# First attention of a four-layer kernel: float32r operands in two 64-row tiles, the first unit projected directly, units unrolled

## The chip, the cores and the metric

The kernel runs on one core of one Trainium2 chip. The metric is the device time of the whole program in microseconds, the median of several runs. The engines are TensorE (PE for matmuls, PEld for weight loads), VectorE (DVE), ScalarE (ACT), GpSimd (POOL) and SyncE (SP), which here issues every DMA.

## The reference

Four layers follow each other on 2048 tokens (2 sequences of 1024) of 128 features: an attention, a mixture of eight experts, a second attention with a Taylor feature map, and a gated feed-forward. Each adds to x what it makes of the normalised x. The change touches the first attention alone:

```python
def _L0_attn_ref(x, Wq, Wk, Wv):            # x: (2, 1024, 128), 16 heads of 8
    scale = 1.0 / np.sqrt(DK)
    q = (x @ Wq.T).reshape(B, S, NH, DK).transpose(0, 2, 1, 3)
    k = x @ Wk.T                            # one key and one value head for all
    v = x @ Wv.T
    dist = jnp.einsum('bhqd,bkd->bhqk', q, k) * scale
    dist = jax.nn.softmax(dist, axis=-1)
    att = jnp.einsum('bhqk,bkd->bhqd', dist, v)
    return att.transpose(0, 2, 1, 3).reshape(B, S, DIM_V)
x = x + _L0_attn_ref(_layernorm(x), L0_attn_Wq, L0_attn_Wk, L0_attn_Wv)
```

## The kernel before

`first_attention` works in 16 units: 4 chunks of 512 queries times 4 groups of 4 heads. A head has only 8 features, so full precision is bought with rows: queries and keys are cut into three bfloat16 parts, and the nine products of parts are stacked into 72 rows of one matmul. Three more rows carry the negated row maximum, in three parts, so that the score matmul itself subtracts it. `k_op` holds the stacked keys, `q_op` (in `arena`) the stacked queries.

Each unit needs two passes over the keys. In the first (`maximum`, L360), for each of 16 items (4 query tiles times 4 heads) two matmuls fill one of two pair banks with 128 x 1024 scores, and VectorE takes their row maximum (`reduce`, L594). In the second (`scores`, L373), for each of 8 key tiles and each of 4 heads one matmul makes 128 x 512 transposed scores, with the maximum already subtracted, in one of two banks (head modulo 2). ScalarE exponentiates them (L519), and four fp32 matmuls in four column strips of 32 (`values`, L380, eight instructions) accumulate probabilities times values. A column of ones in the values gives the softmax's sum. At the end of a unit ScalarE copies the result out (L532), TensorE transposes it (`outputs`, L404), and VectorE divides and adds to x (`add_result`).

TensorE's program is written out by hand and runs in order. For key tile kt of unit u it is: scores of head 0, both halves of one maximum item, scores of head 1, the values of key tile kt-1, scores of head 2, half a maximum item, scores of head 3, the other half. The maxima belong to later units: `EARLY` = 4 of a unit's 16 items are made two units ahead. Scores of a head wait until the exponential of the head that last used their bank has been read; values wait for the four exponentials of their key tile; the first scores of a unit wait for the unit's maximum rows (`s_ndma`).

The maximum rows go round through four engines. VectorE negates the 16 maxima (L601), GpSimd cuts them into three parts (four instructions), TensorE transposes them (L390), ScalarE copies them to SBUF (L526), and SP writes them by DMA into rows 72 to 74 of `q_op` (`rows`, L727).

The query rows are also placed by DMA. One matmul projects a chunk's queries for all heads, ScalarE, VectorE and GpSimd split them into three parts, and SP issues nine copies of 128 KB each (`copies`, L723), each from 128 partitions into 8 partitions of `q_op`, in rows of 1 KB. SP issues the copies of chunks 0, 1 and 2, then the maximum rows of unit 0, then the copies of chunk 3, then the rows of the other units in a loop, and last the loads of the first experts' weights. All of this and the projections of keys, queries and values stand ahead of the first unit; 20 maximum items do too. GpSimd first fills the arena's lower rows with zeros (L673).

Units 1 to 14 run in hardware loops. In the last unit the next layer's normalisation (L91, L78, L102) is woven in, and GpSimd splits the first experts' weights (L172 to L178) at the same time.

Of the kernel before, what the change touches and what calls it, by code (L numbers as in the profile page):

```python
# [181 lines left out]
def build(nc, x_in, wq0, wk0, wv0, marks0, rw, rb, gate_w, up_w, down_w, wqk1, wv1, wo1, g1, wg2, wu2, wd2, out):  # L182
    ctx = ExitStack()
    with ctx:
# [3 lines left out]
        def sem(name):  # L188
# [7 lines left out]
            "parts": sb("parts", [P, 4, 3, CH], BF16),  # L196
        }
        x, xnT = b["x"], b["xnT"]
        ident, ident16 = b["ident"], sb("ident16", [P, P], BF16)
# [6 lines left out]

        arena = sb("arena", [STACK, UNITS * HG * CH], BF16)

# [33 lines left out]
        def router_products(pe, tiles):  # L242
# [3 lines left out]
            for t in tiles:  # L246
# [4 lines left out]
        first_attention(nc, ctx, sb_first, sem, b, norms, norm_banks, banks, pair_banks, arena, split,  # L251
                        router_products, w_up, s_exp_w, s_gu, probs, work, ident16,
                        s_x, s_w0, x_dram, wq0, wk0, wv0, marks0,
# [9 lines left out]

        y_sb = sb("y_sb", [P, PAIRS + 1, SEQ])
# [7 lines left out]
def first_attention(nc, ctx, sb, sem, b, norms, norm_banks, banks, pair_banks, arena, split_ops, router_products, w_up,  # L272
                    s_exp_w, s_gu, probs, work, ident16,
                    s_x, s_w0, x_dram, wq0, wk0, wv0, marks0, later_loads):

    x, xnT, ident = b["x"], b["xnT"], b["ident"]

    q_op = arena[:, :].rearrange("r (u h n) -> r u h n", u=UNITS, h=HG)
    q_rows = arena[:, :].rearrange("r (c m) -> r c m", c=CHUNKS)
    k_op = sb("k_op", [STACK, TOKENS], BF16)  # L280
    v_op = sb("v_op", [P, TILES, 32])
    wq_sb, wk_sb, wv_sb = sb("wq0_sb", [P, P]), sb("wk0_sb", [P, STACK]), sb("wv0_sb", [P, DH0])


    k_marks = sb("k_marks", [STACK, 3])
    q_parts = b["parts"]
    k_high, k_middle = (sb(f"k_{n}", [STACK, CH], BF16) for n in ("high", "middle"))
    q_rest = work[:, 0:CH]
    k_rest = work[0:STACK, CH:2 * CH]
    tops = sb("tops", [P, UNITS, TPC, HG])  # L290
    zero = sb("zero", [P, TPC, HG])
    neg, neg_rest = sb("neg", [P, TPC, HG]), sb("neg_rest", [P, TPC, HG])
    neg_parts = sb("neg_parts", [P, TPC, 3, HG], BF16)
    neg_t = sb("neg_t", [3 * HG, CH], BF16)
# [5 lines left out]
    s_zeroed, s_const = sem("s_zeroed"), sem("s_const")  # L300
    s_qproj, s_qhi, s_qrest, s_qmid, s_qlo = (sem(f"s_q_{n}") for n in ("proj", "hi", "rest", "mid", "lo"))
    s_kproj, s_khi, s_krest, s_kmid, s_k = (sem(f"s_k_{n}") for n in ("proj", "hi", "rest", "mid", "op"))
    s_copied = [sem("s_copied0"), sem("s_copied1")]
    COPIES = 16 * len(PRODUCTS0)
    s_vproj, s_v = sem("s_vproj"), sem("s_v")

    s_mx, s_red = sem("s_mx"), sem("s_red")  # L310
    s_neg, s_nhi, s_nrest, s_nmid, s_nparts = (sem(f"s_n_{n}") for n in ("neg", "hi", "rest", "mid", "parts"))
# [3 lines left out]
    neg_bank = banks[3][:, :].bitcast(BF16)  # L315


    with nc.Block() as block:
        MAXES = TPC * HG


        PROJECT_K, PROJECT_Q = 3, 6


        NORM_TURNS, NORM_RSTDS = (3, 4, 6), (1, 2, 5)
        K_HIGH, Q_HIGH, K_MIDDLE = 5, 9, 11
        EARLY = 4
        EXPS = HG * KT

        def score_bank(u, h):  # L330

            if isinstance(u, int) and u == UNITS - 1 and h >= 2:
                return pair_banks[h - 2][:, 1, :]
            return banks[h % 2][:, :]

        @block.tensor
        def _(pe):
            def project_k(c):

                pe.wait_ge(norm.done, c + 1)  # L340
                if c:
                    pe.wait_ge(s_krest, c)
                nc.tensor.matmul(banks[3][0:STACK, :], wk_sb[:], xnT[:, CH * c:CH * (c + 1)],
                                 start=True, stop=True).then_inc(s_kproj, 1)

            def project_q_v(c):
                if c:
                    pe.wait_ge(s_qrest, c)
                nc.tensor.matmul(banks[2][:, :], wq_sb[:], xnT[:, CH * c:CH * (c + 1)], start=True, stop=True).then_inc(s_qproj, 1)
                for k in range(TPC):  # L350
                    mm = nc.tensor.matmul(banks[c % 2][:, DH0 * k:DH0 * (k + 1)],
                                          xnT[:, CH * c + P * k:CH * c + P * (k + 1)], wv_sb[:], start=True, stop=True)
                mm.then_inc(s_vproj, 1)

            def maximum(u, i, half, bt):

                t, h = i // HG, i % HG
                if half == 0 and not (isinstance(u, int) and u == 0 and i < 2):
                    pe.wait_ge(s_red, u * MAXES + i - 1)
                mm = nc.tensor.matmul(pair_banks[i % 2][:, half, :], q_op[:, u, h, P * t:P * (t + 1)],  # L360
                                      k_op[:, bt * SEQ + half * CH:bt * SEQ + (half + 1) * CH], start=True, stop=True)
                if half:
                    mm.then_inc(s_mx, 1)

            def scores(u, kt, h, bt):

                if isinstance(u, int) and u == UNITS - 1 and (kt or h >= 2):

                    if kt:
                        pe.wait_ge(s_exp, u * EXPS + HG * (kt - 1) + h + 1)  # L370
                elif not (isinstance(u, int) and u == 0 and kt == 0 and h < 2):
                    pe.wait_ge(s_exp, u * EXPS + HG * kt + h - 1)
                nc.tensor.matmul(score_bank(u, h), k_op[:, bt * SEQ + P * kt:bt * SEQ + P * (kt + 1)],  # L373
                                 q_op[:, u, h, :], start=True, stop=True).then_inc(s_sc, 1)

            def values(u, kt, bt):

                pe.wait_ge(s_exp, u * EXPS + HG * (kt + 1))
                for h in range(HG):
                    mm = nc.tensor.matmul(banks[2][32 * h:32 * h + 32, :], v_op[:, bt * KT + kt, :],  # L380
                                          probs[:, 2 * (kt % 2) + h // 2, h % 2, :], start=(kt == 0), stop=(kt == KT - 1))
                mm.then_inc(s_pv, 1)

            def negated(u):

                pe.wait_ge(s_nparts, u + 1)
                if not (isinstance(u, int) and u <= 1):
                    pe.wait_ge(s_added, u - 1)
                for t in range(TPC):
                    mm = nc.tensor.transpose(neg_bank[0:3 * HG, P * t:P * (t + 1)],  # L390
                                             neg_parts[:, t, :, :].rearrange("p n h -> p (n h)"), ident16[:])
                mm.then_inc(s_nt, 1)

            def outputs(u, final=False):

                pe.wait_ge(s_pvcopy, u + 1)


                if final:
                    pe.wait_ge(s_added, u)  # L400
                else:
                    pe.wait_ge(s_ncopied, u + 2)
# [4 lines left out]
            def unit(u, bt, bt_1, bt_2, first=False):  # L407

                u_is_last = isinstance(u, int) and u == UNITS - 1
                if u_is_last:  # L410
                    pe.wait_ge(s_red, UNITS * MAXES)
                last_bt = bt - 1 if isinstance(u, int) and u == UNITS // 2 else bt

                def part_of_maximum(kt, n):
                    i = EARLY + 2 * kt + n // 2
                    if i < MAXES and bt_1 is not None:
                        maximum(u + 1, i, n % 2, bt_1)
                    elif i >= MAXES and bt_2 is not None:
                        maximum(u + 2, i - MAXES, n % 2, bt_2)

                for kt in range(KT):
                    if kt == 0:
                        pe.wait_ge(s_ndma, 16 * (u + 1))
                    for h in range(HG):
                        scores(u, kt, h, bt)


                        for n in ((0, 1), (), (2,), (3,))[h]:
                            part_of_maximum(kt, n)
                        if h == 1:  # L430
                            if kt:
                                if kt == 1 and not first:
                                    pe.wait_ge(s_pvcopy, u)
                                values(u, kt - 1, bt)
                            elif not first:
                                values(u - 1, KT - 1, last_bt)
                    if kt == 2 and not first:
                        outputs(u - 1)
                    if kt == 6 and bt_1 is not None:
                        negated(u + 1)  # L440

                    if u_is_last and kt in NORM_TURNS:
                        next_norm.tensor(pe, NORM_TURNS.index(kt), norm_banks)

            half = UNITS // 2
# [3 lines left out]
            pe.wait_ge(s_w0, 64)  # L449
            for c in range(2):  # L450
                project_k(c)
# [1062 lines left out]
```

## Time and profile before

| what | value |
|---|---|
| median of 3 runs | 1082.28 us (1082.17 to 1083.49) |
| profiled execution | 1080.62 us, span 1078.6 us, mean granted clock 0.941 |
| PE busy, PEld busy | 975.4 us (90%), 434.2 us (40%) |
| DVE, ACT, POOL busy | 666.3, 596.6, 93.8 us |
| first scores of unit 0, 1, 6 | 78.85, 106.46, 232.28 us from the span's start |
| last exponential of the first attention | ends at 484.4 us |

The page's busy shares are averages over stages with different limits. PE's busy time counts matmuls whose ends are modelled, so that a busy PE can still be waiting between them. In a timeline each row is one instruction, or several of a kind in a row ("x4"), with its start, its length, and in brackets the idle time of its engine before it and what ended that.

### The profile page before, as it was taken

To read this page: it belongs to the slowest core of one execution; us is meant where nothing else is said; L and a number is where in the kernel's file an instruction comes from. 1 tells how busy PE (TensorE), PEld (TensorE's weight loads), DVE (VectorE), ACT (ScalarE), POOL (GpSimd) and SP (SyncE) were. 2 spreads that over 40 slices of the span, in tenths; PEclk is the share of its full clock that TensorE was granted. 3 is DMA by queue.
4 is the path that set the end of the run, shared out by engine and by line. 5 is a ranking of instruction groups with operands and counts; after the bars stand their busy time and mean duration, and the time that the engine had idled before them with its cause. 6 is when DMAs were issued, how large, how long until landed. Compare 5 with 4: busy or idle time off the path is not lost. (4 is left out here: it accounts for less than half of the span.)

```text
span 1078.6 us, 17107 instructions
## 1 busy us (share of the span) xinstructions
PE 975.4 (90%) x5144; PEld 434.2 (40%) x5144; DVE 666.3 (62%) x1146; ACT 596.6 (55%) x1016; POOL 93.8 (9%) x147
## 2 busy tenths in 40 slices
PE   3459999999999999978999995799899899989998
PEld 2202222222222222226888882233233363333386
DVE  6467787777878778665655573355456456545533
ACT  3116777777777777773222233467567527656631
POOL 5100000000000000030131302000000000000000
PEclk9658999999999999988999995799899899989999
DMA  2553000000000000012010107523242222400001
GB/s 57 61 65 38 1 0 0 0 1 2 1 1 0 1 0 1 2 30 67 16 29 15 29 1 87 65 32 45 33 49 32 32 32 33 55 7 0 0 1 40
DMA packets 31412, 25.91 MB, mean 24 GB/s; under 512 B 3536, under 2 KB 31120, under 8 KB 31376
## 3 DMA queue, kind: packets, MB, share of 16 engines
q1 hardware_dynamic: 31376, 25.44, 16.2%
q8 instruction: 22, 0.36, 0.1%
q14 instruction: 14, 0.11, 0.1%
HBM read 6.88 MB, written 1.05 MB: 7 GB/s over the span
## 5 line engine op out<-in xcount | busy, mean ns | idle before, releaser
L594 DVE TENSOR_REDUCE tops<-pair 128x1024 f32 (+1 forms) x256 | 303.8, 1220 | 80.5 <-PE pair L360 79.6
L519 ACT ACTIVATE probs<-bank 128x512 f32<-128x512 f32 x496 | 277.0, 596 | 101.3 <-PE bank L373 96.3
L1225 ACT ACTIVATE probs<-pair 128x1024 f32<-128x1024 f32 x192 | 151.2, 812 | 107.3 <-PE pair L1105 106.8
L373 PE MATMUL bank<-arena,k_op 96*128 (+1 forms) x496 | 191.5, 390 | 12.5 <-DMA arena<-neg_t 6.8
L360 PE MATMUL pair<-k_op,arena 96*128 96x512 bf16 x512 | 179.7, 397 | 20.2 <-DVE tops L594 10.4
L1121 PE MATMUL bank<-probs,v_sb 128*64 128x512 f32 (+3 forms) x768 | 169.5, 522 | 0.0
L380 PE MATMUL bank<-probs,v_op 128*32 128x512 f32 x1024 | 138.2, 612 | 3.6 <-ACT probs L519 2.4
L373 PEld LDWEIGHTS bank<-arena,k_op 96*128 96x128 bf16 x496 | 48.1, 97 | 193.0 <-ACT probs L519 144.2
L1317 DVE TENSOR_SCALAR probs<-probs 128x1024 f32<-128x1024 f32 (+3 forms) x160 | 86.4, 540 | 39.3 <-ACT probs L1225 37.7
L1105 PE MATMUL pair<-arena 96*128 (+4 forms) x384 | 98.6, 340 | 6.9 <-DMA arena<-parts 6.4
L798 PE MATMUL pair<-x_parts,w_parts 128*128 128x512 f32 x384 | 98.8, 407 | 4.1 <-DVE work L881 2.5
L853 ACT ACTIVATE work<-pair 128x512 f32<-128x512 f32 x64 | 38.1, 598 | 104.9 <-PE pair L798 104.9
L1312 DVE SCALAR_TENSOR_TENSOR probs<-probs,w_down 128x256 f32<-128x256 f32 x128 | 53.9, 421 | 60.2 <-ACT probs L1225 58.1
L798 PEld LDWEIGHTS pair<-x_parts,w_parts 128*128 128x128 f32 x384 | 71.2, 192 | 18.6 <-DVE work L881 2.9
L360 PEld LDWEIGHTS pair<-k_op,arena 96*128 (+1 forms) x512 | 45.6, 100 | 63.9 <-DVE tops L594 22.4
L881 DVE TENSOR_TENSOR work<-work,pair 128x512 f32<-128x512 f32 x64 | 43.6, 685 | 41.3 <-ACT work L853 41.3
L1105 PEld LDWEIGHTS pair<-arena 96*128 (+1 forms) x384 | 29.2, 100 | 97.5 <-issue 82.3
L1121 PEld LDWEIGHTS bank<-probs,v_sb 128*64 128x64 f32 x768 | 38.9, 137 | 63.8 <-issue 45.5
L809 PEld LDWEIGHTS bank<-w_down,work 128*128 128x128 f32 x512 | 62.1, 192 | 2.8 <-issue 0.4
L809 PE MATMUL bank<-w_down,work 128*128 128x128 f32 x512 | 62.3, 275 | 0.0
L1094 PE MATMUL bank<-wv_sb,xnT 128*128 (+1 forms) x256 | 41.8, 312 | 19.3 <-DMA arena<-parts 18.0
L1094 PEld LDWEIGHTS bank<-wv_sb,xnT 128*128 128x128 f32 x256 | 35.5, 214 | 38.7 <-issue 32.0
(139 smaller groups left out, 743.4 us busy)
## 6 DMA issues: line engine op xcount, KB each, us to landing
arena<-parts SPq DMA_DIRECT2D x132, 128.0 KB, 4.6
x<-x_in SPq DMA_DIRECT2D x4, 256.0 KB, 3.2
w_up<-gate_w SPq DMA_DIRECT2D x8, 128.0 KB, 2.0
w_up<-up_w SPq DMA_DIRECT2D x8, 128.0 KB, 2.2
w_down<-down_w SPq DMA_DIRECT2D x8, 128.0 KB, 2.2
out<-x SPq DMA_DIRECT2D x4, 256.0 KB, 2.3
w_down<-wqk SPq DMA_DIRECT2D x12, 64.0 KB, 4.6
wv_sb<-wv SPq DMA_DIRECT2D x1, 512.0 KB, 3.9
```

What stands on the lines that cost most here:

```text
L360: mm = nc.tensor.matmul(pair_banks[i % 2][:, half, :], q_op[:, u, h, P * t:P * (t + 1)], k_op[:, bt * SEQ + half * CH:bt * SEQ + (half + 1 ...
L373: nc.tensor.matmul(score_bank(u, h), k_op[:, bt * SEQ + P * kt:bt * SEQ + P * (kt + 1)], q_op[:, u, h, :], start=True, stop=True).then_inc ...
L380: mm = nc.tensor.matmul(banks[2][32 * h:32 * h + 32, :], v_op[:, bt * KT + kt, :], probs[:, 2 * (kt % 2) + h // 2, h % 2, :], start=(kt == ...
L519: nc.scalar.activation(probs[:, 2 * (kt % 2) + h // 2, h % 2, :], score_bank(u, h), ACT.Exp, scale=SCALE0).then_inc(s_exp, 1)
L594: nc.vector.tensor_reduce(tops[:, u, i // HG, i % HG:i % HG + 1], pair_banks[i % 2][:, :, :], axis=AX.XY, op=ALU.max).then_inc(s_red, 1)
L798: mm = nc.tensor.matmul(pair_banks[f][:, m, :], split.w[:, slot, wp, DFF0 * m + P * f:DFF0 * m + P * (f + 1)], split.x[:, xp, CH * c:CH * ...
L809: mm = nc.tensor.matmul(banks[c % 2][:, P * t:P * (t + 1)], hidden[:, c % 2, f, P * t:P * (t + 1)], w_down[:, slot, f, :], start=(f == 0), ...
L1094: mm = nc.tensor.matmul(banks[2][:, P * k:P * (k + 1)], xnT[:, col:col + P], wv_sb[:, bass.ds((g - PAIRS * bt) * P, P)], start=True, stop= ...
L1105: mm = nc.tensor.matmul(pair_banks[i % 2][:, h, q0:CH], qk_op[:, 1, head, P * kt:P * (kt + 1)], qk_op[:, 0, head, CH * c + q0:CH * (c + 1) ...
L1121: mm = nc.tensor.matmul(banks[c][DV1 * h:DV1 * (h + 1), q0:CH], v_sb[:, kt, DV1 * h:DV1 * (h + 1)], probs[:, i % 4, h, q0:CH], start=(kt = ...
L1225: nc.scalar.activation(probs[:, i % 4, :, q0:CH], pair_banks[i % 2][:, :, q0:CH], ACT.Square, bias=1.0, scale=0.25).then_inc(s_square, 1)
L1317: mm = nc.vector.tensor_scalar(tile[:, :, q0:CH], tile[:, :, q0:CH], 1.0, None, ALU.add)
```

## The change

Only the first attention is rewritten.

- Operands become float32r in two parts, high and low, and only three products of parts are kept. Each stands twice (`PRODUCTS0` has six entries, 48 rows), the scale is halved, and two mark rows carry the negated maximum as high and low: 50 rows of a tile of 64. Heads 0 and 1 of a group lie in partitions 0 to 63, heads 2 and 3 in 64 to 127, so that scores and maxima, in their new order, alternate between two row tiles of TensorE.
- In a key tile the order is scores 0, half an item, scores 1, the other half, values, scores 2, half, scores 3, half. `EARLY` becomes 8.
- Unit 0's query rows are not copied by DMA: two matmuls with a stacked weight (`wq0_first`) project them straight into place. Later units' rows come through 12 copies of 128 KB per chunk, each from 64 partitions into 8, in rows of 2 KB.
- Only chunks 0 and 1 are normalised, only keys 0 and 1, queries 0 and values of sequence 0 are projected ahead of unit 0. The rest is done inside units 0 to 5, by two tables (`MIDDLE`: at key tile 3; `END`: at key tile 7).
- SP's order becomes: copies of chunk 0, rows of unit 0, the experts' loads, and then per unit its rows, with the copies of chunk 1 ahead of the rows of unit 1, and those of chunks 2 and 3 ahead of the rows of unit 6. A unit's mark rows are two DMAs instead of one.
- GpSimd negates and splits the maxima itself (two instructions, no VectorE step), and no longer writes zeros. All 16 units are unrolled.

```diff
+ROWS, SLOTS = 64, 2
-PRODUCTS0 = [(n // 3, n % 3) for n in range(9)]
+PRODUCTS0 = [(0, 0), (0, 1), (1, 0), (0, 0), (0, 1), (1, 0)]
+COPIES0 = 2
+MARKS = 2
+KROWS = MROW + MARKS
...
+    q_op = sb("q_op", [P, UNITS, SLOTS, CH], F32R)
+    q_first = sb("q_first", [P, SLOTS, CH], F32R)
+    q_parts = sb("q_parts", [P, 2, 2, CH], F32R)
+    k_op = sb("k_op", [P, TOKENS], F32R)
...
+    EARLY = 8
+    ITEM_HEADS = (2, 0, 3, 1)
+    NORM_UNIT = {0: 2, 1: 3}
+    MIDDLE = {0: ("query", 1), 1: ("turn", 2), 2: ("turn", 3), 3: ("key", 2), 4: ("value", 1), 5: ("query", 3)}
+    END = {3: ("key", 3), 4: ("query", 2)}
+    def row_tile(h, rows):
+        return slice(ROWS * (h // SLOTS), ROWS * (h // SLOTS) + rows)
+    def query_rows(u, h, rows):
+        return (q_first[row_tile(h, rows), h % SLOTS, :] if u == 0 else q_op[row_tile(h, rows), u, h % SLOTS, :])
...
+            def maximum(n, half):
+                u, t, h = item(n)
+                if half == 0:
+                    if u == 0:
+                        pe.wait_ge(s_first, SLOTS)
+                    else:
+                        pe.wait_ge(s_copied[u // GROUPS], COPIES)
+                    pe.wait_ge(s_k, CHUNKS if u >= UNITS // 2 else 2)
+                    if n >= 2:
+                        pe.wait_ge(s_red, n - 1)
+                mm = nc.tensor.matmul(pair_banks[n % 2][:, half, :], query_rows(u, h, MROW)[:, P * t:P * (t + 1)],
+                                      k_op[row_tile(h, MROW), first_key:first_key + CH], start=True, stop=True)
...
+                for kt in range(KT):
+                    if kt == 0:
+                        pe.wait_ge(s_ndma, NDMA * (u + 1))
+                    scores(u, kt, 0)
+                    part_of_maximum(kt, 0)
+                    scores(u, kt, 1)
+                    part_of_maximum(kt, 1)
+                    last_values(kt)
+                    scores(u, kt, 2)
+                    part_of_maximum(kt, 2)
+                    scores(u, kt, 3)
+                    part_of_maximum(kt, 3)
+                    if kt == 1 and u:
                         outputs(u - 1)
+                    if kt == 3 and u in MIDDLE:
+                        if u:
+                            pe.wait_ge(s_ratio, u)
+                        perform(MIDDLE[u])
+                    if kt == 5 and not last:
+                        if u in MIDDLE:
+                            consumed(MIDDLE[u])
+                        elif u:
+                            pe.wait_ge(s_ratio, u)
                         negated(u + 1)
+                    if kt == 7 and u in END:
+                        pe.wait_ge(s_ncopied, u + 2)
+                        perform(END[u])
...
+            project_k(0, banks[3])
+            project_first(0, banks[2])
+            project_k(1, banks[0])
+            pe.wait_ge(s_k, 1)
+            project_first(1, banks[3])
+            pe.wait_ge(s_first, 1)
+            project_q(0, banks[2])
+            project_v(0, banks[1])
+            for n in range(MAXES + 2):
+                for half in range(2):
+                    maximum(n, half)
             negated(0)
+            for n in range(MAXES + 2, MAXES + EARLY):
+                for half in range(2):
+                    maximum(n, half)
...
+            def step(u):                                   # VectorE
+                for k in range(MAXES):
+                    n = MAXES * (u + 1) + EARLY + k
+                    if n < UNITS * MAXES:
+                        reduce(n)
+                    if k == 2 and u - 1 in END:
+                        perform(END[u - 1])
+                    if k == 5 and u:
+                        add_result(u - 1)
+                    if k == 10 and u in MIDDLE:
+                        perform(MIDDLE[u])
...
             def copies(c):                                 # SyncE
-                sp.wait_ge(s_zeroed, c + 1)
                 sp.wait_ge(s_qlo, c + 1)
+                for r in range(P // ROWS):
+                    for n, (part, _) in enumerate(PRODUCTS0):
+                        first = ROWS * r + DH0 * n
+                        sp.dma_start(q_op[first:first + DH0, GROUPS * c:GROUPS * (c + 1), :, :].rearrange("d u s n -> d (u s n)").bitcast(F32),
+                                     q_parts[ROWS * r:ROWS * (r + 1), c % 2, part, :].bitcast(F32)).then_inc(s_copied[c], 16)
             def rows(u):
                 sp.wait_ge(s_ncopied, u + 1)
+                for n in range(MARKS):
+                    target = q_first[MROW + n:P:ROWS, :, :] if u == 0 else q_op[MROW + n:P:ROWS, u, :, :]
+                    sp.dma_start(target.bitcast(F32), neg_t[HG * n:HG * (n + 1), :].bitcast(F32)).then_inc(s_ndma, 16)
...
             copies(0)
-            copies(1)
-            copies(2)
             rows(0)
-            copies(3)
-            with sp.Fori(1, UNITS) as u:
-                rows(u)
-            sp.wait_ge(s_ndma, 16 * UNITS)
             for dst, src, signal in later_loads:
                 sp.dma_start(dst, src).then_inc(signal, 16)
+            for u in range(1, UNITS):
+                if u == 1:
+                    copies(1)
+                if u == 6:
+                    copies(2)
+                    copies(3)
+                rows(u)
```

## Rows read from the trace of the kernel before

**Rows 1.** Busy time in units 1 to 5 (engines, then PEclk, DMA share, GB/s).

```profile
106.10:231.60 125.50, 122.68 (x680) 35.16 (x680) 99.38 (x100) 93.01 (x171) 4.40 (x20) 1.00 0.00 1
```

**Rows 2.** Timeline: unit 0's first values, then a steady tile (start, length, instruction).

```profile
84.10 1.94 PE L380 MATMUL bank<-probs,v_op 128*32 128x512 f32 x8
...
121.32 2.32 ACT L519 ACTIVATE probs<-bank 128x512 f32<-128x512 f32 x4 [0.72 <-PE bank L373]
121.97 0.10 PEld L373 LDWEIGHTS bank<-arena,k_op 96*128 96x128 bf16 x1 [0.53 <-ACT probs L519]
122.64 0.38 PE L373 MATMUL bank<-arena,k_op 96*128 x1
122.94 1.07 PE L380 MATMUL bank<-probs,v_op 128*32 128x512 f32 x8
123.94 0.39 PE L373 MATMUL bank<-arena,k_op 96*128 x1
```

**Rows 3.** Timeline of a key tile of unit 14, in which no maxima are left.

```profile
450.58 2.24 ACT L519 ACTIVATE probs<-bank 128x512 f32<-128x512 f32 x4 [0.72 <-PE bank L373]
451.72 0.10 PEld L373 LDWEIGHTS bank<-arena,k_op 96*128 96x128 bf16 x1 [0.39 <-ACT probs L519]
452.04 1.07 PE L380 MATMUL bank<-probs,v_op 128*32 128x512 f32 x8
453.04 0.60 PE L373 MATMUL bank<-arena,k_op 96*128 96x512 bf16 x2
453.47 1.09 ACT L519 ACTIVATE probs<-bank 128x512 f32<-128x512 f32 x2 [0.64 <-PE bank L373]
```

**Rows 4.** Groups by line: reductions (busy, mean ns), float32r matmuls and fp32 loads elsewhere.

```profile
L594 DVE TENSOR_REDUCE tops<-pair 128x1024 f32 (+1 forms) x256 | 303.8, 1220 | 80.5 <-PE pair L360 79.6
L798 PE MATMUL pair<-x_parts,w_parts 128*128 128x512 f32 x384 | 98.8, 407 | 4.1 <-DVE work L881 2.5
L809 PEld LDWEIGHTS bank<-w_down,work 128*128 128x128 f32 x512 | 62.1, 192 | 2.8 <-issue 0.4
```

**Rows 5.** Timeline of the prologue: normalisation, a projection at either clock, a split, values.

```profile
3.54 0.87 DVE L78 BATCH_NORM_STATS2 bn<-x 128x6 f32<-128x128 f32 x4 [3.54 <-DMA x<-x_in]
21.09 1.11 DVE L91 TENSOR_SCALAR xn<-x,mv,rstd 128x128 f32<-128x128 f32 x4 [0.66 <-DVE mv L81]
14.29 1.91 PE L343 MATMUL bank<-xnT,wk_sb 128*96 128x512 f32 x2
17.93 1.07 PE L343 MATMUL bank<-xnT,wk_sb 128*96 128x512 f32 x2
19.70 0.95 PE L351 MATMUL bank<-wv_sb,xnT 128*128 128x8 f32 x8
17.77 0.69 DVE L579 TENSOR_TENSOR work<-bank,parts 128x512 f32<-128x512 f32 x1
```

**Rows 6.** Timeline: SP's issue of the copies, and who waited behind them.

```profile
20.52 40.96 SPq L723 DMA_DIRECT2D arena<-parts  x27
78.85 0.61 PE L373 MATMUL bank<-arena,k_op 96*128 96x512 bf16 x1 [3.01 <-DMA arena<-neg_t]
```

**Rows 7.** Stretches of copies: 27 into 8 partitions, the pause behind, 24 into 16.

```profile
21.90:77.20 55.30, 27.32 (x75) 8.59 (x74) 34.29 (x44) 8.65 (x19) 7.84 (x8) 0.60 0.56 64
77.20:77.90 0.70, 0.00 (x0) 0.00 (x0) 0.00 (x0) 0.00 (x0) 0.00 (x0) 0.50 0.00 0
654.50:682.60 28.10, 12.42 (x40) 7.38 (x40) 8.15 (x23) 6.53 (x12) 3.54 (x3) 0.56 1.07 114
```

**Rows 8.** DMA issues around 670 us, just behind those 24 copies (KB, us to landing).

```profile
w_down<-wqk SPq DMA_DIRECT2D x1, 64.0 KB, 12.9
```

**Rows 9.** Timeline: a unit's first scores behind its maximum rows.

```profile
131.60 0.39 PE L373 MATMUL bank<-arena,k_op 96*128 x1 [0.32 <-DMA arena<-neg_t]
```

**Rows 10.** Timeline of unit 15: the next layer's normalisation, and ACT's wait behind it.

```profile
464.00 4.42 DVE L91 TENSOR_SCALAR xn<-x,mv,rstd 128x128 f32<-128x128 f32 x4 [10.15 <-ACT rstd L104]
469.65 0.30 ACT L102 ACTIVATE logv<-mv,eps 128x4 f32<-128x4 f32 x1 [3.61 <-DVE mv L81]
```

More of the change, by code:

```diff
@@ L355, in maximum, with project_first @@
[L355 to L361, printed above, removed]
+            def project_first(s, bank):
+                nc.tensor.matmul(bank[:, :], wq_first[:, s, :], xnT[:, 0:CH], start=True, stop=True).then_inc(s_fproj, 1)
@@ new lines, in project_q, with project_v @@
+            def project_q(c, bank):
+                pe.wait_ge(norm.done, c + 1)
+                nc.tensor.matmul(bank[:, :], wq_sb[:], xnT[:, CH * c:CH * (c + 1)],
+                                 start=True, stop=True).then_inc(s_qproj, 1)
+            def project_v(bt, bank):
+                pe.wait_ge(norm.done, 2 * bt + 2)
+                for k in range(KT):
+                    t = KT * bt + k
+                    mm = nc.tensor.matmul(bank[:, DH0 * k:DH0 * (k + 1)], xnT[:, P * t:P * (t + 1)], wv_sb[:], start=True, stop=True)
+                mm.then_inc(s_vproj, 1)
@@ L405, in outputs, with unit, last_values @@
                 mm.then_inc(s_ot, 1)
[L407 to L410 removed]
+            def unit(u):
+                last = u == UNITS - 1
+                if last:
                     pe.wait_ge(s_red, UNITS * MAXES)
[L412 removed]
                 def part_of_maximum(kt, n):
[L415 to L419, printed above, removed]
+                    n, half = MAXES * (u + 1) + EARLY + 2 * kt + n // 2, n % 2
+                    if n < UNITS * MAXES:
+                        maximum(n, half)
+                def last_values(kt):
+                    if kt:
+                        if kt == 1 and u:
+                            pe.wait_ge(s_pvcopy, u)
+                        values(u, kt - 1)
+                    elif u:
+                        values(u - 1, KT - 1)
@@ L487, in _ @@
+            negated(0)
+            for n in range(MAXES + 2, MAXES + EARLY):
+                for half in range(2):
+                    maximum(n, half)
+            pe.wait_ge(s_v, 1)
+            pe.wait_ge(s_qlo, 1)
+            for u in range(UNITS):
+                unit(u)
+            values(UNITS - 1, KT - 1)
             router_products(pe, range(0, TPC))
-            outputs(UNITS - 1, final=True)
+            outputs(UNITS - 1)
             router_products(pe, range(TPC, TILES - TPC))
@@ new lines, in _ @@
+            for c in range(2):
+                dve.wait_ge(s_x[c], 16)
+                norm.statistics(dve, c)
+            for c in range(2):
+                norm.normalise(dve, c)
+            dve.wait_ge(s_w0, 80)
+            split_k(0, banks[3])
+            split_first(0, banks[2])
+            split_k(1, banks[0])
+            split_first(1, banks[3])
+            reduce(0)
+            split_q(0, banks[2])
+            for n in range(1, MAXES + EARLY):
+                reduce(n)
+            for u in range(UNITS - 1):
+                step(u)
```

446 lines of the change are left out of this document (188 added, 258 removed).

## The prediction

> **What bounds the kernel now.** I read the busy times by stretches first, then timelines of single key tiles, then the chain of waits and the DMA issues of the prologue. In units 1 to 5, PE looks like the bound: 122.68 of 125.50 us busy at a granted clock of 1.00 [rows 1]. The timeline says otherwise [rows 2]. Follow one lap: the exponential of head 2 starts at 121.32; its bank is read at 121.97 (+0.65), where the weight load ends an idle time released by ACT; two half items and scores 1 take until 122.64 (+0.67); the values start at 122.94 (+0.30), the next head 2's scores at 123.94 (+1.00), and their exponential 0.43 later, at 124.37. That is a lap of 3.05 us, a ring through ACT and PE's written order, and DVE with two reductions of 303.8/256 = 1.19 us [rows 4] fits inside. Where no maxima are left [rows 3] the lap is 1.14 + 0.32 + 1.00 + 0.43 = 2.89 us: head 2's exponential, head 3's, scores 1, values, scores 2. So 240 ns of maxima per half item cost nearly nothing today, and no order that keeps values behind scores 1 gets below 2.89 by shortening maxima alone.
>
> Ahead of unit 0 the queue is the bound. SP issues 27 copies from 20.52 on, and the first scores wait until 78.85 for rows that stand behind them [rows 6]. The copies move 64 GB/s from 21.9 to 77.2, and then the queue is empty [rows 7]: 55.3/27 = 2.05 us each. All this is from the profiled execution (1080.62 us; span 1078.6), which is 1.66 below the median of 1082.28.
>
> **What a copy costs after the change.** A new copy also has 128 KB and 8 destination partitions, but 64 rows of 2 KB in place of 128 of 1 KB. Is the price by row or by destination? Later in the same trace 24 copies of 128 KB, in rows of 1 KB too, go into 16 partitions: 28.1/24 = 1.17 us each at 114 GB/s [rows 7]. Same rows, twice the partitions, little over half the time: so I take the price by destination, and 2.05 us stays. Its lower bound is half of it, 1.02. A chunk then costs 12 × 2.05 = 24.6 us where nine cost 18.5. The queue is in order: a 64 KB load issued just behind those 24 copies landed after 12.9 us [rows 8].
>
> The Trainium skill (SBUF — State Buffer, "Door 1: The DMA port swizzle") has DMA bandwidth go by the ports that the partitions reach, 27.2 GB/s each; eight partitions reach two, an estimate from that page of 2.4 us for 128 KB, where the trace shows 2.05. By that rule the 48 copies would be 0.36 us dearer each and the sum about 17 us higher; the measured figure is the one used.
>
> **The start: −23.9 us.** The statistics of two chunks start at 3.54 with four steps of 0.87; with their small steps and normalisations of 1.11 [rows 5], xnT of two chunks stands at about 8.3, by my estimate. Then two matmul pairs at 1.91 (the clock is still at its 1.2 GHz level), three at 1.07 (2.4 GHz) and the values at 0.95 per eight, with splits of 0.69 between them [rows 5]. I put the first maximum at 17.2, its reduction's end and a split of queries 0 at 19.9. Copies of chunk 0 start 1.4 us after their issue (20.52 to 21.9 [rows 6, 7]) and end at 19.9 + 1.4 + 24.6 = 46. Sixteen items of unit 0 need no copy and are done by then (16 × 1.19 from 17.2: 37), but items 16 and on belong to unit 1 and wait. From 46: one matmul item 1.0, six reductions of 1.19, and 0.9 to the first scores: 55.0, against 78.85. If the copies were free, unit 0 would start at about 46.
>
> **A key tile: +0.14 us × 128 = +17.9.** In the new order head 3's exponential still has to be read before scores 1 follow, and values still wait behind scores 1 and now behind a half item more. Start from 2.89 [rows 3]. The weight load of four-byte operands is 0.19 (L809's mean) against 0.10 for bf16 [rows 3, 4]; it stands exposed before scores 1 and scores 2: +0.18. The half item between scores 1 and values costs from 0 (hidden while the values wait for head 3's exponential) to a whole float32r matmul, 98.8/384 = 0.26 [rows 4]; I take the pace of back-to-back loads, 62.1/512 = 0.12. Sum 3.19 against 3.05. Bounds: 2.89 (row tiles and loads hide everything; −20.5 us over 128 tiles) and 3.33 (+36). No row of before has a 64-row tile, so its gain is known from neither end. Reductions stay within: 2 × 1.19.
>
> **Waits: +49.8 us.** SP's program is in order and so is its queue. The copies of chunk 1 stand ahead of the rows of unit 1, and are released by the split of queries 1 at unit 0's key tile 3. I put that split at 20.9 us after unit 0's first scores (a cold tile +1.5, five tiles of 3.19, the half items' and split's 3.4): the table names key tile 3, but VectorE gets to it behind ten reductions of its step. Then 1.4 + 24.6 + 1.0 for the rows behind: 47.8 us. Unit 0 is 28.5 long by itself (8 × 3.19, +1.5 cold, +1.5 at its end). Stall 19.3. The copies of chunks 2 and 3, 24 of them, stand ahead of the rows of unit 6; they are free once unit 5's rows are gone and queries 3 are split in unit 5, about 6.0 after it began: 6.0 + 1.4 + 49.2 + 1.0 = 57.5, against a unit of 27.0. Stall 30.5. PE, ACT and DVE have nothing else to do in either: all that PE could do ahead is queued behind the waiting scores in its program. Nothing of it comes back later, since the units behind it are bound by their ring. What hid such copies in before was the prologue, where they were paid once.
>
> **Smaller terms.** After each stall PE restarts at the 1.2 GHz level: eight value matmuls took 1.94 us at unit 0's beginning against 1.07 [rows 2], after a pause at 0.50 granted [rows 7]; with the scores' part I take 1.5 per restart, +3.0 (bounds 0 and 5). Mark rows by two DMAs instead of one: the first scores waited 0.32 for one [rows 9]; another 0.3 in 15 units is +4.5 (bounds 0 and 15). Work moved into units 0 to 5: five projections of 1.07, sixteen value matmuls (1.9) and two turns of at most 1.07: 9.4 us of PE [rows 5], standing between scores. I take half, +4.7 (bounds 0 and 9.4). The VectorE negation and two GpSimd steps fall away beside other work: 0. In the last unit normalisation took 4.42 where 1.11 is its price alone, and ACT then waited 3.61 [rows 10, 5], while GpSimd split weights; the loads come earlier now and GpSimd is done sooner: −5.5 (bounds −6.9 and 0).
>
> **Sum.** −23.9 + 17.9 + 49.8 + 3.0 + 4.5 + 4.7 − 5.5 = +50.5; 1080.6 + 50.5 + 1.7 = **1133 us**. With tile bounds alone 1097 to 1150; with the small ones, 1095 to 1155.
>
> **Rivals.**
> *A. Copies are paid by row.* Half as many rows: 1.02 us each. For it: rows of 1 KB are small, and the first packets wait their turn. Against it: rows 7, same row size, other destination, 1.17. Chunk 0 lands at 33.6, before unit 0's own 16 items are reduced; unit 0 starts at 46 (−33). Stalls: 20.9 + 1.4 + 12.3 + 1.0 − 28.5 = 7.1, and 6.0 + 1.4 + 24.5 + 1.0 − 27.0 = 5.9. With +24.6 for the rest: −33 + 13 + 24.6 = +4.6, **1087**.
> *B. Two row tiles work side by side*, so that loads and half items vanish from the ring: 2.89 a tile, −38.4 against my sum; units are shorter, so the stalls grow by 2.4: **1097**. For it: scores and maxima alternate between tiles. Against it: values still wait for four exponentials, and a lap without any maxima is no shorter. The Trainium skill (TensorEngine Tiling (Array Packing), "Theoretical Speedup") has up to twice the speed for up to 64 rows, and stands for this rival; no run here shows it yet.
> *C. Not slower: the small mark rows don't wait behind the copies.* If a DMA of eight rows passes a full queue, both waits go and with them their restarts: 1133 − 52.8 = **1080**, and 1062 if the tile stays at 3.05. It decides from the point where the two waits together are under 2.3 us. For it: the rows have few packets, and 16 engines share the work (share 0.56 under the copies [rows 7]). Against it: the load of rows 8, and unit 0's own rows in [rows 6].
>
> **Chances.** The forecast 0.62 (own range 1100 to 1155), A 0.10, B 0.13, C 0.10, others 0.05. C and A with B together carry nearly all of faster: 0.12; within 0.2%, about what a measurement of this kernel can tell, 0.04; slower 0.84. The range, 1085 to 1155, takes in A and B, and leaves out C and what lies beyond both ends.
>
> **What would show it.** First scores at about 55 us. Before the first scores of units 1 and 6, idle time of PE of about 19 and 30 us, ended by a DMA of mark rows, with the DMA share at 0.56 and 64 GB/s. Key tiles near 3.2 us at full clock. No 3.6 us wait of ACT in unit 15. I am wrong if those two waits are short, if copies run well above 64 GB/s, or if a steady tile is under 3.05.

## The result and the profile after

The changed kernel takes 1132.94 us (median of 4 runs, 1130.72 to 1135.66) against 1082.22 us (1081.96 to 1083.49): a ratio of 1.0461, with a 95% interval of 1.0439 to 1.0483. It is slower, and the forecast was 1133. The total agrees to less than a microsecond, but not every term does: a key tile that I made too dear by some 26 us is made up for by an end of the first attention that came out 21 us dearer than I had it, and by smaller terms, as shown further down.

The waits of PE over the changed kernel's whole span (engine and line, what it waited for: us in total, times, longest):

```profile
PE bank L390 <- DMA q_op<-neg_t: 58.5, 12, 31.5
...
PE pair L376 <- DMA q_op<-q_parts: 9.3, 1, 9.3
```

The timeline of the changed kernel around the copies and the first scores of units 0, 1 and 6 (start, length, instruction, idle time before it and its releaser); it answers to [rows 6]:

```profile
18.61 8.03 SPq L742 DMA_DIRECT2D q_op<-q_parts  x12
...
45.92 1.29 PE L376 MATMUL pair<-k_op,q_op 48*128 48x512 f32 x4 [9.28 <-DMA q_op<-q_parts]
...
55.87 0.62 PE L390 MATMUL bank<-q_first,k_op 50*128 50x512 f32 x1
...
87.14 1.13 SPq L751 DMA_DIRECT2D q_op<-neg_t  x2
106.27 0.79 PE L390 MATMUL bank<-q_op,k_op 50*128 50x512 f32 x1 [21.00 <-DMA q_op<-neg_t]
...
215.73 23.49 SPq L742 DMA_DIRECT2D q_op<-q_parts  x24
239.26 3.21 SPq L751 DMA_DIRECT2D q_op<-neg_t  x2
...
266.45 0.79 PE L390 MATMUL bank<-q_op,k_op 50*128 50x512 f32 x1 [31.47 <-DMA q_op<-neg_t]
```

Read it from the idle times in brackets. Unit 0 now starts at 55.87, 23.0 us earlier than before. Then PE stands still for 21.00 us ahead of unit 1 and for 31.47 us ahead of unit 6, each time until mark rows land that stand behind 12 or 24 copies.

Stretches of the changed kernel: unit 0's first 18.9 us, the copies ahead of unit 1, six steady units, and the last 50 us of the first attention, which are the second part of unit 14 and unit 15 (engines' busy time, then PEclk, DMA share, GB/s); they answer to [rows 1, 7]:

```profile
56.10:75.00 18.90, 18.38 (x70) 6.50 (x69) 13.42 (x23) 10.37 (x20) 0.50 (x2) 0.56 0.00 0
...
88.00:106.00 18.00, 0.00 (x0) 0.00 (x0) 0.00 (x0) 0.00 (x0) 0.00 (x0) 0.55 0.49 59
...
293.40:442.40 149.00, 131.93 (x819) 46.67 (x818) 121.12 (x115) 108.57 (x205) 2.85 (x12) 1.00 0.01 1
...
484.00:534.00 50.00, 46.00 (x150) 14.35 (x142) 12.56 (x40) 26.29 (x53) 6.21 (x6) 0.50 0.00 1
```

Six steady units take 149.0 us, 24.83 each, against 25.10 in [rows 1]: a steady unit has become slightly faster, and PE is busy for 89% of it where it was for 98%. The last row is the surprise: at the end PE runs at a granted clock of 0.50, its 1.2 GHz level, for 50 us.

A steady key tile of the changed kernel, the answer to [rows 2, 3]:

```profile
304.53 2.27 ACT L554 ACTIVATE probs<-bank 128x512 f32<-128x512 f32 x4 [0.82 <-PE bank L390]
...
305.18 0.50 PE L390 MATMUL bank<-q_op,k_op 50*128 50x512 f32 x1 [0.45 <-ACT probs L554]
...
305.29 0.47 PE L376 MATMUL pair<-k_op,q_op 48*128 48x512 f32 x1
...
305.67 0.50 PE L390 MATMUL bank<-q_op,k_op 50*128 50x512 f32 x1
...
305.68 0.50 PE L376 MATMUL pair<-k_op,q_op 48*128 48x512 f32 x1
...
306.11 1.07 PE L398 MATMUL bank<-probs,v_op 128*32 128x512 f32 x8
...
307.10 0.50 PE L390 MATMUL bank<-q_op,k_op 50*128 50x512 f32 x1
...
307.11 0.50 PE L376 MATMUL pair<-k_op,q_op 48*128 48x512 f32 x1
...
307.63 2.26 ACT L554 ACTIVATE probs<-bank 128x512 f32<-128x512 f32 x4 [0.83 <-PE bank L390]
```

A score matmul (L390) and a half item (L376) start within 0.01 to 0.11 us of each other, each in its own row tile: they run side by side. The lap is 0.65 + 0.49 + 0.44 + 0.99 + 0.53 = 3.10 us. And a piece of the end, in which no maxima are left:

```profile
488.33 1.93 PE L398 MATMUL bank<-probs,v_op 128*32 128x512 f32 x8
490.19 1.22 PE L390 MATMUL bank<-q_op,k_op 50*128 50x512 f32 x2
...
505.42 0.30 ACT L106 ACTIVATE logv<-mv,eps 128x4 f32<-128x4 f32 x1
506.06 1.12 DVE L95 TENSOR_SCALAR xn<-x,mv,rstd 128x128 f32<-128x128 f32 x4 [25.10 <-ACT rstd L108]
```

Eight value matmuls take 1.93 us, as in unit 0's cold start of before [rows 2], and key tiles take 4.5 to 5.2 us. Normalisation is at 1.12 us, as forecast, and no longer at the 4.42 of [rows 10], and ACT's step ahead of it has no wait in front.

Where the time went, from first exponential to first exponential of each unit, in the two profiled executions (before, after): unit 0's start 79.5 to 56.5, −23.0; unit 0 without the stall 27.5 to 29.6, +2.1; the two stalls +52.5; the restarts in units 1 and 6 +2.2; the rest of units 2 to 5 +1.9; units 7 to 13 −1.8; units 14 and 15 51.2 to 66.9, +15.7; the rest of the program 594.1 to 596.7, +2.6. Sum +52.2, of 52.1 between the two spans.

### The profile page after: what moved, and what is told of

Read it like the earlier page. It is cut to its first block and busy times, and to the rows that moved or that the text cites. A ratio compares the mean times of both kernels' runs of the same rounds, so it can differ in the third digit from the quotient of the medians.

```text
span 1130.7 us, 15575 instructions
## 1 busy us (share of the span) xinstructions
PE 972.5 (86%) x5148; PEld 465.3 (41%) x5148; DVE 657.5 (58%) x1128; ACT 584.0 (52%) x1008; POOL 68.2 (6%) x106
## 5 line engine op out<-in xcount | busy, mean ns | idle before, releaser
L638 DVE TENSOR_REDUCE tops<-pair 128x1 f32<-128x1024 f32 x256 | 310.8, 1223 | 136.3 <-PE pair L376 136.3
L554 ACT ACTIVATE probs<-bank 128x512 f32<-128x512 f32 x496 | 269.6, 595 | 174.1 <-PE bank L390 169.4
L390 PE MATMUL bank<-q_op,k_op 50*128 50x512 f32 x464 | 200.6, 486 | 87.5 <-DMA q_op<-neg_t 58.5
L376 PE MATMUL pair<-k_op,q_op 48*128 48x512 f32 x480 | 197.1, 479 | 10.2 <-DMA q_op<-q_parts 9.3
L390 PEld LDWEIGHTS bank<-q_op,k_op 50*128 50x128 f32 x464 | 79.2, 193 | 253.2 <-ACT probs L554 177.1
L398 PE MATMUL bank<-probs,v_op 128*32 128x512 f32 x1024 | 151.1, 665 | 4.5 <-ACT work L567 2.3
L376 PEld LDWEIGHTS pair<-k_op,q_op 48*128 48x128 f32 x480 | 81.8, 194 | 15.2 <-DMA q_op<-q_parts 10.0
```

The lines of the kernel that those rows point to most:

```text
L376: mm = nc.tensor.matmul(pair_banks[n % 2][:, half, :], query_rows(u, h, MROW)[:, P * t:P * (t + 1)], k_op[row_tile(h, MROW), first_key:fir ...
L390: nc.tensor.matmul(score_bank(u, h), k_op[row_tile(h, KROWS), key:key + P], query_rows(u, h, KROWS), start=True, stop=True).then_inc(s_sc, 1)
L554: nc.scalar.activation(probs[:, 2 * (kt % 2) + h // 2, h % 2, :], score_bank(u, h), ACT.Exp, scale=SCALE0 / COPIES0).then_inc(s_exp, 1)
L638: nc.vector.tensor_reduce(tops[:, u, t, h:h + 1], pair_banks[n % 2][:, :, :], axis=AX.XY, op=ALU.max).then_inc(s_red, 1)
```

## The experiments

Four things were to be settled: whether the stalls come from the order of SP's queue or from the copies as such; how a copy is paid; what the row tiles are worth; and why the clock falls at the end.

### The mark rows ahead of the copies

```diff
+                if u == 6:
+                    copies(2, [0])
+                rows(u)
                 if u == 1:
                     copies(1)
                 if u == 6:
-                    copies(2)
+                    copies(2, [1])
+                if u == 7:
                     copies(3)
-                rows(u)
```

> The changed kernel with SP's order alone altered: the copies of chunk 1 go behind the mark rows of unit 1, those of chunk 2 half ahead of and half behind the rows of unit 6, those of chunk 3 behind the rows of unit 7. Theory 1 (the 20.9 and 31.4 us ahead of units 1 and 6 are only the place of the rows in the queue): both waits go under 1 us, and the two cold restarts with them (1.0 and 1.2 us longer units 1 and 6), 1132.9 - 52.3 - 2.2 = 1078, range 1075 to 1082, a little faster than before the change. Theory 2 (the copies must be paid somewhere, as work that the units share): the units under the copies get longer or the maxima of units 4, 8 and 12 wait for them, and the time stays over 1090.

Measured: 1075.29 us (median of 4; 1055.72 to 1082.08), against 1081.53 for the kernel before the change (1079.40 to 1084.00). Its runs spread with the clock: the slowest had a mean granted clock of 0.914, the fastest 0.948. In the profiled run (1074.99 us, 0.922), PE's waits for the mark rows and the stretch of the last unit:

```profile
PE bank L390 <- DMA q_op<-neg_t: 9.5, 13, 1.9
```

```profile
442.00:479.00 37.00, 33.77 (x112) 10.50 (x111) 12.55 (x40) 20.31 (x42) 0.00 (x0) 0.50 0.00 1
```

58.5 us of waits have become 9.5, the longest 1.9. The same 36 copies run beside units 1 and 5 to 7 and cost little there; the most is unit 2 (26.99 us in place of 24.84), whose mark rows stand behind the copies of chunk 1, and which then runs its first tiles at the lower level of the clock:

```profile
111.82 0.50 PE L390 MATMUL bank<-q_op,k_op 50*128 50x512 f32 x1 [1.92 <-DMA q_op<-neg_t]
...
113.40:120.40 7.00, 6.74 (x30) 2.63 (x26) 3.91 (x4) 3.69 (x8) 0.00 (x0) 0.51 0.00 0
```

Theory 1 holds: the stalls were the place in the queue. In the profiled run the last unit remains at 0.50, so this loss is another one. It need not occur in every run: a mean clock of 0.948 over a span of 1054.0 us makes some 110 us at the lower level, 0.922 over 1073.3 makes 167, by my estimate, and the 57 us between them are about as long as the stretch at 0.50 at the end, which runs from 442 to about 503 us. So the fastest run probably kept its clock at the end without any help; no trace of it was kept.

### The mark rows on a queue of their own

```diff
+                for n in range(MARKS):                 # in ScalarE's program, behind its copy to neg_t
+                    nc.scalar.dma_start(target.bitcast(F32), neg_t[HG * n:HG * (n + 1), :].bitcast(F32)).then_inc(s_ndma, 16)
...
-                rows(u)                                # in SP's, which now issues copies alone
...
```

> The changed kernel with the mark rows issued by ScalarE, right behind its copy of them, on a queue of its own; the copies keep their place and time on SP's. Theory 1 (the two waits are the order within one queue): the waits of 20.9 and 31.4 us ahead of units 1 and 6 fall under 3 us each although the copies run at the same time, total 1132.9 - 52 = 1075 to 1084. Theory 2 (the copies hold the DMA engines themselves, so that small rows wait wherever they are queued): waits of 10 us and more stay, total 1100 to 1133.

Measured: 1128.95 us (median of 4; 1119.83 to 1139.99), slower than the kernel before the change (1082.00) by 3.5% or more in every run; its runs spread too far to tell it from the change. The timeline of the profiled run (1119.83 us) at unit 1's start:

```profile
87.10 1.06 ACTq L567 DMA_DIRECT2D q_op<-neg_t  x2
...
101.08 0.79 PE L390 MATMUL bank<-q_op,k_op 50*128 50x512 f32 x1 [10.83 <-DMA q_op<-neg_t]
```

Theory 2's numbers came out, theory 1's did not; but the two waits also fell, from 21.0 and 31.5 to 10.8 and 11.0 us. Mark rows that were issued at 87.1 on a queue with nothing ahead of them still needed until 101.1 under the copies. So part of the wait was the order, and the rest is that rows on another queue are slow too while the copies run. The order of issue cures it, a second queue only in part. In addition every steady unit became 0.8 us longer (25.64 against 24.82), all of it in the one lap in which ScalarE, which is on the ring, issues its two DMAs (3.91 us against 3.10; the pair took 1.06 to issue). The Trainium skill (DMA: Bandwidth & Descriptors, "Back-pressure in remote DMA") says that stalled writes stall a DMA engine's other queues too; it says so of copies between cores. This run agrees in that rows of another queue waited some 14 us under copies within one core; it does not show that stalled writes are the reason.

### The copies in another order

```diff
-                for r in range(P // ROWS):
-                    for n, (part, _) in enumerate(PRODUCTS0):
+                for n, (part, _) in enumerate(PRODUCTS0):
+                    for r in range(P // ROWS):
```

> The changed kernel with the same 12 copies per chunk in another order: each copy into partitions 0 to 47 is followed by its twin into partitions 64 to 111, in place of six and then six. Theory 1 (a copy costs by the destination partitions that are written at a time, and the queue works on neighbours at once): twins share less, 12 copies in 14 to 20 us in place of 25, the waits ahead of units 1 and 6 fall by 5 to 11 and 10 to 22 us, unit 0 starts 5 to 9 us earlier, total 1095 to 1115. Theory 2 (one copy after the other, 2.05 us each, or paid by bytes of the queue): no change, 1131 to 1135.

Measured: 1134.38 us (1126.51 to 1135.07), ratio 1.0469 (1.0434 to 1.0505). A stretch of the copies ahead of unit 1, and PE's waits:

```profile
85.00:104.00 19.00, 0.74 (x4) 0.57 (x4) 0.00 (x0) 0.00 (x0) 0.00 (x0) 0.56 0.47 57
```

```profile
PE bank L390 <- DMA q_op<-neg_t: 58.4, 12, 31.8
```

The same rate and the same waits: these neighbours in the queue gain nothing from writing other partitions than the copy before them. Theory 2 holds. What in a copy sets its price is not shown by that; [rows 7] add that the DMA share was 0.56 under copies into 8 partitions and 1.07 under those into 16, as if half as many of the 16 engines took part, which no view here separates.

### One row tile, and none

```diff
-        return slice(ROWS * (h // SLOTS), ROWS * (h // SLOTS) + rows)
+        return slice(0, rows)                          # one row tile
```

> The changed kernel with all four heads of a group read from partitions 0 to 63, so that every score and maximum matmul runs in the one row tile (heads 2 and 3 then repeat heads 0 and 1; the instructions, their shapes and waits are the same). Theory 1 (scores of one tile and maxima of the other run side by side, which is why a steady key tile took 3.10 us and not my 3.19): each of the four pairs in a key tile is serial, 0.22 to 0.26 us more for each of the two on the ring, a key tile of 3.4 to 3.6 us, total 1132.9 + 116 x 0.4 = about 1180 (1165 to 1190). Theory 2 (the ring through ACT hides the half items, row tiles are worth nothing): key tile 3.10 to 3.2, total within 10 us of 1133.

```diff
+        return slice(0, P)                             # the whole array
...                                                     # GpSimd zeroes rows without operands ahead of unit 0
```

> The changed kernel with scores and maxima read from all 128 partitions in place of 64, so that there are no row tiles (rows without operands are zeros; heads 2 and 3 repeat heads 0 and 1, and each score is the sum of two; instructions, columns and waits are the same). Theory 1 (what the clock follows is how much of the array works: one 64-row tile alone does not hold it, two side by side or whole rows do): the clock is 1.00 in units 1 to 13, and in unit 15 too; the pairs are serial, a key tile 3.4 to 3.7 us, total 1150 to 1190. Theory 2 (float32r operands alone lower the clock when nothing runs beside them): the clock is 0.50 throughout as with one row tile, key tiles of 5.9 us, total over 1400.

Measured: one row tile 1432.47 us, ratio 1.3248 (1.3223 to 1.3274); whole array 1146.82 us (2 runs), ratio 1.06 (1.0573 to 1.0627), of which some 12 us are a later start, since the zeros are written first (first exponential at 68.4 us in place of 56.5). Three hundred microseconds of steady units in one row tile, and three neighbouring matmuls of it:

```profile
400.00:700.00 300.00, 300.00 (x868) 137.95 (x860) 128.79 (x121) 125.55 (x215) 3.31 (x14) 0.50 0.00 1
```

```profile
450.06 0.62 PE L376 MATMUL pair<-k_op,q_op 48*128 48x512 f32 x1
450.48 0.62 PE L390 MATMUL bank<-q_op,k_op 50*128 50x512 f32 x1
450.91 0.62 PE L376 MATMUL pair<-k_op,q_op 48*128 48x512 f32 x1
```

Stretches of the whole-array kernel, steady and at the end without maxima:

```profile
400.00:480.00 80.00, 79.79 (x405) 36.75 (x406) 60.41 (x57) 53.44 (x101) 1.43 (x6) 1.00 0.01 2
...
520.00:545.00 25.00, 21.91 (x116) 8.75 (x116) 6.55 (x27) 19.98 (x41) 9.65 (x8) 1.00 0.01 2
```

And four matmuls of one of its key tiles:

```profile
300.76 0.50 PE L391 MATMUL bank<-q_op,k_op 128*128 128x512 f32 x1
...
301.11 0.40 PE L377 MATMUL pair<-k_op,q_op 128*128 128x512 f32 x1
...
301.35 0.40 PE L391 MATMUL bank<-q_op,k_op 128*128 128x512 f32 x1
...
301.58 0.40 PE L377 MATMUL pair<-k_op,q_op 128*128 128x512 f32 x1
```

The whole array answers two questions at once. Score and half item now start 0.23 to 0.35 us after one another, and a unit takes 27.01 us, 3.38 per key tile, just under theory 1's 3.4 to 3.7: the row tiles are worth 0.27 us a key tile at full clock (3.38 to 3.10), neither nothing nor all. And its clock is 1.00 even in the last unit, which takes 22.0 us without any maxima. With the same instructions in one row tile PE is busy for 300.00 of 300 us and the clock stays at 0.50, in key tiles of 5.9 us. My 3.4 to 3.6 us for that run missed it, since I had not thought of the clock. The matmuls there follow each other by 0.42 to 0.43 us, and none of them shows an idle time before it. So float32r is not what lowers the clock here, nor is idle time: in these traces it stays at the lower level where the matmuls of scores and maxima run in one 64-row tile at a time. Two tiles side by side, or 128 rows, kept the upper level once it was reached. The changed kernel's unit 15, in which scores alternate between two tiles but have no partner, took 36.91 us, the one-tile kernel's 36.99.

The Trainium skill (TensorE: Matmul & The Clock Gate, "What's actually happening") has the clock follow how busy PE has been. The row of the one-tile kernel disagrees with that as it stands: PE was busy throughout, and the clock was at the lower level.

### Something beside the last scores

```diff
                     if n < UNITS * MAXES:
                         maximum(n, half)
+                    else:
+                        fill(kt, n, half, last)       # a matmul like a half item, into a bank half that nobody reads
```

> The changed kernel with matmuls of no use added where the maxima run out: unit 14 from key tile 4 on and unit 15, in the places of the maxima (four per key tile, two from key tile 3 of unit 15 on), into bank halves that nobody reads. Theory 1 (PE does too little there to keep its clock: granted 0.50 from 484 to 534, key tiles of 4.5 to 5.2 us in place of 3.1): more work on PE makes it faster, the clock stays at 1.00, units 14 and 15 fall from 66.9 to about 52 us, total 1117 to 1120. Theory 2 (the clock or the tiles suffer from something else that begins at 480, GpSimd's weight splits or the next normalisation): the clock stays at 0.50, and each key tile gets up to 2 us longer, total 1133 to 1157.

Measured: 1111.85 us (1106.63 to 1115.90), ratio 1.0275 (1.0241 to 1.0309). The last two units:

```profile
470.00:500.00 30.00, 26.06 (x164) 9.08 (x168) 15.41 (x23) 22.05 (x42) 10.16 (x10) 1.00 0.01 2
500.00:522.00 22.00, 19.75 (x130) 7.50 (x122) 11.77 (x39) 18.88 (x42) 0.00 (x0) 1.00 0.00 1
```

More matmuls, and 21 us less than the change, more than the 13 to 16 that I expected: the clock stays at 1.00, unit 14 takes 24.84 us and unit 15 22.93, against 29.95 and 36.91. GpSimd's weight splits (10.16 us) run at the same place in unit 14 as they did, so they are not the cause. The end's loss is the clock, and the clock is lost behind the point where the maxima run out, which with `EARLY` = 8 is 12 key tiles before the end: during unit 14 in the changed kernel's trace, at the start of unit 15 in that of the rows issued first (unit 14 took 25.15 us there).

### Both edits, and a warm start

The first is the rows ahead of the copies together with the filling; the second adds pairs of unused matmuls ahead of unit 0.

> Both edits together: rows ahead of the copies, and matmuls of no use where the maxima run out. Theory 1 (the two losses are independent): 1132.9 - 52.3 - 2.2 - 19 to 23 = about 1057, range 1052 to 1062, faster than the kernel before the change by 2%. Theory 2 (the clock falls for some other cause that the filling met by chance): units 14 and 15 stay at 62 us or more, 1070 to 1080.

```diff
+                if 1 <= n < MAXES:
+                    warm(2 if n < MAXES - 1 else 24)  # pairs of matmuls, one in each row tile
...                                                     # and one pair after each later item
```

> As the kernel with both edits, and pairs of matmuls of no use (one in each row tile) between the maxima ahead of unit 0 and through its wait for the copies. Theory 1 (unit 0's first four key tiles are slow, 4.6 us each in place of 3.1, because PE did too little ahead of them): clock 1.00 from unit 0's first scores, unit 0 in 25 to 26 us in place of 29.9, total 4 to 6 us under that kernel. Theory 2 (the clock needs the scores and values themselves, or the filling delays the maxima): no gain, or up to 8 us more.

Measured: both edits 1060.09 us (median of 5, 1055.46 to 1060.32), ratio 0.9778 (0.9755 to 0.9801): inside theory 1's range, 2.2% faster than the kernel before the change, and 73 us under the change. Against the change the edits gave 58 and 21 us by the medians when each was alone, and 73 together: near the sum, as it should be if the two losses are independent. With the warm start 1057.64 us (1050.81 to 1065.55), ratio 0.9772 (0.9734 to 0.9810): unit 0 takes 26.34 us in place of 29.70, but starts 1.0 us later, and the two ratios cannot be told apart. In the kernel with both edits, unit 0 and units 7 to 13:

```profile
56.50:86.20 29.70, 27.36 (x130) 9.70 (x129) 22.64 (x30) 18.77 (x36) 0.50 (x2) 0.74 0.02 4
242.00:416.00 174.00, 153.77 (x952) 54.34 (x952) 141.34 (x134) 126.70 (x239) 3.33 (x14) 1.00 0.08 11
```

and unit 0 with the warm start:

```profile
56.00:75.00 19.00, 17.20 (x84) 6.00 (x86) 15.64 (x25) 11.94 (x24) 0.50 (x2) 0.81 0.00 1
```

The granted clock of those 19 us rose from 0.56 to 0.81, not to 1.00, and the unit is 3.4 us shorter. But theory 1 is not shown by that, since unit 0 differs as much between kernels that do the same work up to its end: without any warm start it took, its stall left out, 26.2 us in the trace with the copies in another order and 31.1 in that with the filled end. The first 18 us of unit 0 in the former:

```profile
57.00:63.40 6.40, 6.40 (x24) 2.87 (x23) 5.63 (x12) 3.58 (x6) 0.00 (x0) 0.50 0.01 3
63.50:75.00 11.50, 10.25 (x60) 3.44 (x62) 9.79 (x12) 8.73 (x19) 0.50 (x2) 1.00 0.00 0
```

What the warm start gains in all is inside the spread of the runs.

## Why the prediction was right, and where it was not

- **The price of a copy**: right. The copies ran at 59 GB/s against 64 in [rows 7], and 12 of them took from 18.61 to 45.92, 27.3 us where I had 26.0. Rival A (paid by row) falls: the rate did not rise with rows of 2 KB. That the number of destination partitions sets the price still rests on [rows 7] alone.
- **The start**: −23.9 forecast, −23.0 measured; PE waited 9.28 us for the copies of chunk 0 where I had put 9.
- **The stalls**: 19.3 and 30.5 forecast, 21.0 and 31.5 measured, and shown to be the order of the queue by the rows issued first. Rival C (small rows pass the copies) falls as stated; on a queue of their own they pass half-way.
- **The key tile**: with the marks' +4.5 I had +22.4 us; measured, a unit is 0.27 us shorter, −4 over 16. Too dear by 26 us, in two parts. The lap is 3.10, not 3.19: against [rows 3] the step from scores 1 to values grew by 0.12 and the one from scores 2 to the exponential by 0.10, 0.21 in all where I had added two weight loads and a half item, 0.30. I put the loads in series with everything, while the other row tile works beside them. The larger part: I compared laps, not units. Eight laps of 3.05 are 24.4 us, but a unit of before took 25.10 [rows 1]; 0.7 us went into transposes and marks for which a PE at 98% had no room: by the starts of head 2's exponentials, three laps of a unit of before are longer than the rest, 3.25 to 3.31, those with the two groups of transposes and with the wait for mark rows. With PE at 89% they cost next to nothing: the eight laps of a steady unit are 3.09 to 3.16. The +4.5 for two mark DMAs went the same way. The wait itself grew as I had it, from 0.3 us [rows 9] to 0.6, but the lap that holds it takes 3.09 us like its neighbours, and the next one 3.16. Rival B (2.89 a tile) had the mechanism, side by side, and not its size.
- **The last unit**: −5.5 forecast, and +15.7 with unit 14. Its own step was sound: normalisation fell from 4.42 to 1.12, and with the clock held the last unit takes 22.93 us against 26.64. What failed is that I took the clock for granted at 1.00 wherever PE is busy. Part of the 3.7 us between 26.64 and 22.93 is clock too, since the kernel before had itself a stretch at the lower level in its last unit:

```profile
470.20:477.00 6.80, 5.91 (x22) 1.91 (x26) 6.54 (x18) 5.51 (x12) 2.08 (x2) 0.50 0.00 1
```

- **Restarts and moved work**: +3.0 and +4.7 forecast. Units 1 and 6 are 1.3 us longer than a steady one each, units 3 to 5 together 3.2. But unit 0 started cold for 17 us (nearly four key tiles of some 4.6), which I had at one tile. Such restarts vary: unit 1 is 6.3 us longer than a steady unit in the trace of the copies in another order, and unit 6 in that of the filled end.
- **The range**: its outer ends, 1095 to 1155, were narrower than my own bounds for the smaller terms make it when they are added up, about 1083 to 1173.

So the forecast of the direction and of its cause stands: without the stalls the change is not slower (1075 us), and the two stalls, 52.5 us, are as much as the whole loss. That the total hit 1133 is partly luck: a key tile that I made too dear against a clock that I made too cheap. The start, the work moved into the units and the unrolling had no run of their own; their terms are read from the two traces alone.

## What to carry to other kernels

A bulk copy put ahead of a small transfer in one queue delayed it here by its whole length; look for what the next stage waits for and issue that first, since a second queue saved little more than half of the two waits. Row tiles paid here where two kinds of matmul alternate between them, and had a price where one kind ran out: at a stage's end, read the granted clock of each stretch before explaining a longer tile. When two rings are compared, compare whole units, so that the insertions between laps are counted.

## What the runs showed of the hardware that I had not expected

- PE busy for 300.00 of 300 us in one 64-row tile was granted 0.50; the same instructions over 128 rows 1.00; two 64-row tiles side by side 1.00 in steady units, but 0.56 on average over unit 0's first 18.9 us.
- Matmuls of no use made the program 21 us faster.
- Two DMAs of 8 KB issued on an empty queue needed 14 us to arrive while another queue copied 128 KB pieces into 8 partitions each, at a DMA share of about 0.5.
